# Writing out the loop over groups of tokens in a fused attention and expert kernel

### Which function is being tuned?

```python
x = x + cross_attention_one_head(layernorm(x), ctx, ctx, mask0)      # 128 wide
x = x + fp4_ffn(layernorm(x))                # silu(gate)*up, 352 wide, blocks of 16 quantised
x = x + cross_attention_16_heads(layernorm(x), ctx, mask1)           # 16 heads of 64
t = layernorm(x)
gates = entmax_1_5(t @ Wr + br)              # 8 experts, all of them computed
h = relu(einsum('td,edf->etf', t, W1) + b1)  # 512 wide
x = x + einsum('etd,te->td', einsum('etf,efd->etd', h, W2) + b2, gates)
```

### What does the change do?

The engine loop over groups 2 to 15 becomes a Python loop, so that every pass is emitted as its own instructions and the value of every wait is a constant; the loop in which SyncE issues loads and stores is written out in the same way. The increments of `settled` and their semaphore go.

```diff
--- before.py
+++ after.py
@@ -229,7 +229,6 @@
         x_loaded, ctx_loaded = event("x_loaded", by=16), event("ctx_loaded", by=16)
         mask0_loaded, mask1_loaded = event("mask0_loaded", 2, by=16), event("mask1_loaded", by=16)
         stored = event("stored", by=16, carried=True)
-        settled = event("settled")
 
         cleared, const_set, ident_zero, ident_set = (
             event(n) for n in ("cleared", "const_set", "ident_zero", "ident_set"))
@@ -307,7 +306,7 @@
 
             body("BC", {"A": 0, "S": 0})
             body("SC", {"A": 1, "B": 0})
-            with eng.Fori(2, groups) as g:
+            for g in range(2, groups):
                 body("S", {"A": g, "B": g - 1, "C": g - 2})
             body("SA", {"B": groups - 1, "C": groups - 2})
             body("SAB", {"C": groups - 1})
@@ -316,10 +315,6 @@
 
             return isinstance(g, int) and g == groups - 1
 
-        def settle(eng):
-
-
-            eng.sem_inc(settled.semaphore, 1)
 
         def wide(v, n):
 
@@ -373,28 +368,23 @@
             def prefetch(g):
 
                 sp.wait_ge(*kept_at(g - 1, "pv0"))
-                settle(sp)
                 sp.dma_start(x_in[:, :, :], x_g[g]).then_inc(x_loaded.semaphore, 16)
                 sp.wait_ge(ctx_lo_done.semaphore, ctx_lo_done.at(g - 1, 1))
-                settle(sp)
                 sp.wait_ge(*kept_at(g - 1, "v0"))
                 sp.wait_ge(*kept_at(g - 1, "s0"))
-                settle(sp)
                 sp.dma_start(ct[:, :], ctx_g[g]).then_inc(ctx_loaded.semaphore, 16)
                 sp.dma_start(mask0_s[0:SEQ, :, 0:SEQ], mask0_g[g, 0]).then_inc(mask0_loaded.semaphore, 16)
                 sp.dma_start(mask0_s[SEQ:P, :, SEQ:P], mask0_g[g, 1]).then_inc(mask0_loaded.semaphore, 16)
                 sp.wait_ge(mask1_done.semaphore, mask1_done.at(g - 1, 1))
-                settle(sp)
                 sp.dma_start(mask1_u[:, :], mask1_g[g].partition_broadcast(P)).then_inc(mask1_loaded.semaphore, 16)
 
             def store(g):
                 sp.wait_ge(gated.semaphore, gated.at(g, EXPERTS))
-                settle(sp)
                 sp.dma_start(out_g[g], acc).then_inc(stored.semaphore, 16)
 
             prefetch(1)
             prefetch(2)
-            with sp.Fori(2, groups - 1) as g:
+            for g in range(2, groups - 1):
                 store(g - 2)
                 prefetch(g + 1)
             for g in range(groups - 3, groups):
@@ -819,7 +809,6 @@
                 dve.wait_ge(logit_kept.semaphore, logit_kept.at(g, 1))
                 done(dve.scalar_tensor_tensor(logit[:, :, :], logit[:, :, :], ALPHA_M1,
                                               repeated(br_half[:, :], TILES), ALU.mult, ALU.add))
-                settle(dve)
                 for t in range(TILES):
                     i = dve.max(ranked[:, t, :], logit[:, t, :])
                 done(i)
@@ -1038,7 +1027,6 @@
                 pe.wait_ge(*kept_at(g, last, (hp,)))
                 dst, done = room("s1", (hp,))
                 pe.wait_ge(*free_at(g, "s1", (hp,)))
-                settle(pe)
                 for s in range(SEQS):
                     cols = slice(s * SEQ, (s + 1) * SEQ)
                     for rows in (slice(0, DH), slice(DH, P)):
```

### Where does the old version spend its time?

The page is one execution under the profiler, slowest core; times in us unless marked ns, Lnnn a source line. Parts: engine busy times, 40 slices in busy tenths (PEclk is TensorE's granted clock), DMA queues, the critical chain, the costliest instruction groups (busy, mean ns, idle before and its releaser), DMA issues. The chain is left out here.

```text
span 2062.9 us, 44938 instructions
## 1 busy us (share of the span) xinstructions
PE 1861.5 (90%) x16315; PEld 1633.5 (79%) x16315; DVE 1409.6 (68%) x4046; ACT 1027.8 (50%) x1832; POOL 377.7 (18%) x326
## 2 busy tenths in 40 slices
PE   5489999899989999899999998999999999999988
PEld 4378888787878878788887888878788887878878
DVE  6777777666776667677676776767677666776651
ACT  3264546445464554545545464454545435464443
POOL 2102111121211212021121111212021121211213
PEclk8799999999999999999999999999999999999999
DMA  4000000000000000000000000000000000000000
GB/s 163 15 15 1 6 16 2 21 1 7 15 2 20 1 21 1 2 20 1 21 1 7 15 2 20 1 21 1 2 20 1 21 1 7 15 2 6 1 6 6
DMA packets 33369, 26.56 MB, mean 13 GB/s; under 512 B 10416, under 2 KB 30192, under 8 KB 32880
## 3 DMA queue, kind: packets, MB, share of 16 engines
q1 hardware_dynamic: 33136, 23.38, 3.8%
HBM read 19.18 MB, written 4.19 MB: 11 GB/s over the span
## 5 line engine op out<-in xcount | busy, mean ns | idle before, releaser
L1108 PEld LDWEIGHTS ybank<-w2s,ht 128*128 128x128 f32 x4096 | 544.2, 194 | 54.4 <-ACT ht L573 7.1
L573 ACT ACTIVATE ht<-hbank,b1s 128x512 f32<-128x512 f32 x512 | 352.1, 688 | 471.5 <-PE hbank L894 467.1
L1108 PE MATMUL ybank<-w2s,ht 128*128 128x128 f32 x4096 | 549.1, 278 | 1.2 <-ACT ht L573 0.2
L459 POOL TENSOR_TENSOR setup_area<-setup_area,gates 128x512 f32<-128x512 f32 x128 | 136.1, 1063 | 1368.4 <-DVE setup_area L869 1368.4
L892 PE MATMUL hbank<-x_hi,w_hi 128*128 128x512 f32 x512 | 246.3, 481 | 36.2 <-issue 36.2
L893 PE MATMUL hbank<-x_lo,w_hi 128*128 128x512 f32 x512 | 207.1, 405 | 0.0
L894 PE MATMUL hbank<-x_hi,w_lo 128*128 128x512 f32 x512 | 206.3, 403 | 0.0
L483 ACT ACTIVATE p1t<-bank 64x512 f32<-64x512 f32 x256 | 151.8, 593 | 82.6 <-PE bank L1054 79.4
L463 POOL TENSOR_TENSOR setup_area<-setup_area 128x512 f32<-128x512 f32 x128 | 163.2, 1275 | 11.2 <-POOL setup_area L459 2.2
L786 DVE TENSOR_TENSOR s<-bank,mask_s 128x512 f32<-128x512 f32 x128 | 88.4, 691 | 99.4 <-PE bank L1045 99.4
L1066 PE MATMUL bank<-p1t,v 128*64 128x128 f32 x2048 | 140.5, 279 | 12.8 <-ACT p1t L483 12.7
(11 more groups left out here) (188 smaller groups left out, 3327.1 us busy)
## 6 DMA issues: line engine op xcount, KB each, us to landing
x_in<-in_x SPq DMA_DIRECT2D x16, 256.0 KB, 2.8
ct<-in_ctx_t SPq DMA_DIRECT2D x16, 256.0 KB, 3.1
out<-setup_area SPq DMA_DIRECT2D x16, 256.0 KB, 3.9
mask_s<-in_mask SPq DMA_DIRECT2D x32, 64.0 KB, 2.6
w2s<-in_w SPq DMA_DIRECT2D x1, 2048.0 KB, 10.4
setup_area<-in_w SPq DMA_DIRECT2D x1, 2048.0 KB, 9.9
mask_u<-in_mask SPq DMA_DIRECT2D x16, 64.0 KB, 3.0
v<-in_wkv_t SPq DMA_DIRECT2D x1, 512.0 KB, 5.2
```

What stands on the lines that cost most here:

```text
L459: pool.tensor_tensor(y, y, wide(gates[:, :, e], D), ALU.mult).then_inc(y_weighed.semaphore, 1)
L573: act.activation(ht[:, n % HT_SLOTS, :], hbank[:, n % 2, :], ACT.Relu, bias=b1s[:, n:n + 1])\
L1108: mm = pe.matmul(ybank[:, e % 2, tok(t)], ht[:, (n - 1) % HT_SLOTS, tok(t)], w2s[:, n - 1, :], start=(f == 0 and t == 0), stop=(f == FC - ...
```

### What were the times without the change?

| | before |
|---|---|
| time, median of 3 runs | 2062.45 us (2059.56 to 2063.1) |
| the profiled execution's own time | 2064.74 us |
| its span | 2062.9 us |
| TensorE products busy | 1861.5 us (90%) |
| TensorE weight loads busy | 1633.5 us (79%) |
| VectorE busy | 1409.6 us (68%) |
| ScalarE busy | 1027.8 us (50%) |
| GpSimd busy | 377.7 us (18%) |
| instructions | 44938 |
| mean granted clock of TensorE | 0.971 |

### What did the forecast say?

TensorE was taken to set the time, busy for 90% of the span the loop covers. The sum was 2062.45 - 36.2 (gaps at the jumps) - 3 (handshakes) = 2023 us, range 2010 to 2036.

### Did it help?

Faster: a run takes 3.5% less time than it did.

The kernel with the loop written out takes 1990.72 us (median of 4 runs, 1988.87 to 1991.86) against 2062.18 us before (four runs too), a ratio of 0.9654 with a 95% interval from 0.9637 to 0.967: 71 us faster, where 39 were forecast. The profiled execution has a span of 1987.1 us against 2062.9.

A forecast was written before the change was run, and what follows sets the result against it.

The forecast's parts named there:

- The gap of 36.2 us: TensorE idle before the first tail-expert product opening the loop body, 13 gaps of 2.78 us; all 36.2 us would go.
- 3 us of handshakes: Handshakes elsewhere than at the loop's jumps: a gain of 0 to 10 us, likeliest 3.
- Waits on constants and the dropped increments: Constant wait values and removed increments in the loop would be worth little.
- the step from one transpose of scores to the next: On TensorE, 4.23 us in already written-out group 1 and 4.23 us inside the loop.
- The layer norm behind VectorE's own jump: Layer norm on VectorE starts 2.3 us earlier, so the turn behind the three tail experts finds it ready.
- Code loading: Instruction queue stays at 2.54 MB for 44938 instructions, 57 bytes each, as the loop's body was already loaded anew each time.

### Why was the prediction right in its direction and too small by nearly half?

The main cause of the measured 71 us is TensorE's jump back at the end of each of the loop's passes. It left TensorE idle for 2.8 us while the code at the target was loaded, and time at 1.2 GHz followed. Kept with a hint that announces its target, the same jump costs almost nothing: the kernel took 2003.5 us, 59 of the 71 us, with nothing else changed.

The prediction added up 36.2 us for the gaps at the jumps and 3 us for waits and increments, and gave 2023 us.

- **The gap of 36.2 us would go, and lies on the path.** Right. TensorE's waits held 36.2 us in 13 gaps with no releaser before, and none after. With TensorE alone written out the kernel took 2001.9 us; with all but TensorE written out it took 2054.7 us, and the gaps were there as before (35.2 us).
- **The sum held the gap and 3 us of handshakes, and nothing for the clock.** This is the step that failed. TensorE's busy time fell by 26.7 us for the same 16315 products. Before, the granted clock stood at 0.50, or 1.2 GHz, behind 6 of the 13 jumps and behind 10 of the loop's 14 waits for the feed-forward's gate products, and there one and the same product of an expert took 0.63 us in place of 0.39. After the change no such stretch is left between 200 us and the last group. The page had a mean clock of 0.971, and its slices of some 50 us showed nine tenths or more all along the loop, so the low stretches had to be looked for in windows of a few microseconds around a gap. In straight code with a stall of 9.6 us put in each of 13 passes, the busy time rose by 20.5 us with no jump at all: idle time comes first, the lower clock after it.
- **Waits on constants and the dropped increments would be worth 0 to 10 us, likeliest 3, because the step from one transpose of scores to the next took 4.23 us in the written-out group 1 and in the loop alike.** Too small: they are the rest, about 13 us of idle time in the spans. The comparison was blind to the increments, since the written-out group 1 of the kernel before had them too. After the change the step takes 4.14 us in both. So the register costs TensorE nothing there and the increment 0.09 us; idle time ahead of the score products, which the prediction took to be hidden, fell by 5.8 us. The other part is VectorE's chain of routing steps ahead of the gate products. TensorE waited 1.46 us for it in the written-out group 1 and 1.94 us in the loop, and 1.35 us after: in this loop register work cost 0.48 us in each pass, and increments 0.11. It is no fixed price of a register: with seven passes in each turn of the loop, registers and increments kept, the same wait was 1.53 to 1.94 us. Over the span it fell by 8.2 us.
- **The layer norm behind VectorE's own jump would be ready in time.** Right. With the loop kept on VectorE and TensorE written out, VectorE still stood still for 30.4 us at its jumps, and TensorE never waited for the layer norm behind them.
- **Code loading would stay as it is, at 57 bytes an instruction.** Right for the straight code: no gap of its own appeared. The working was not: the queue's 2.54 MB follow TensorE's code, not that of all engines (2.13 MB with TensorE alone written out, as after the whole change, and 2.54 MB with all but TensorE written out). And the prediction saw that each pass was loaded anew but did not conclude that the gap was this loading. Before, in each of the 13 jumps a 16 KB packet of instructions began 0.9 to 1.6 us after the branch, and the branch took 3.3 to 3.9 us. The Trainium skill (Runtime: NRT & Kernel Launch, Instruction fetch mechanics) has the rule: code is fetched ahead in sequence only, and a taken branch to a target that is not at hand waits for its fetch. The traces agree on the wait; the hint is beyond the rule, since with the target announced the branch took 0.34 to 0.40 us.
- **The range, 2010 to 2036 us, was too high.** The gap alone gives 2026 us; with 26.7 us of clock and 13 us of handshakes it would have been about 1986, near the measured 1990.7.

What stays open is why the lower clock followed 10 of the 14 waits for the gate products before. Their length does not settle it: at 1.9 to 2.0 us, the same wait was followed by time at 1.2 GHz in 4 of 14 groups with TensorE written out alone, in 2 of 14 with the hint, and in 1 of 15 where the routing was made longer in the written-out kernel. These are counts of one execution each. What the three kernels have in common is that TensorE's jump gaps are gone. A jump earlier in the same pass is not needed either: in the kernel before, the first pass of the loop had a low stretch behind this wait with no jump taken yet. The Trainium skill (TensorE: Matmul & The Clock Gate, HAM oscillation — how this bites in real kernels) says that idle gaps of the array cost more than their own length, through the clock. The traces here agree, with 36.2 us of gaps and 25.9 us of busy time going together when the hint was added.

### What carries over to other kernels?

Where the engine that sets the time idles at the top of each pass for no reason that the profile shows, suspect the code at the jump's target, and price the gap with the granted clock behind it: here 36 us of gaps were worth 59. A hint for that one branch gave 59 of the 71 us that writing out the whole loop gave, and seven passes per turn of the loop gave 57. A comparison of written-out with looped code inside one trace prices only what differs between the two, so list what they share before calling it free.

### What did the runs show of the hardware that was not expected?

- A loop's closing branch took 3.3 to 3.9 us on TensorE, and 0.34 to 0.40 us with a hint at the top of the pass. VectorE's branch is recorded with 0.06 us, yet its first instruction behind each jump still came 2.3 us late (30.3 us in 13); in the kernel before an 8 KB packet of instructions on another queue, q14, began 1.0 us after each of these 13 branches.
- A loop loaded more code than its written-out form: TensorE's queue moved 155 packets with 13 jumps, 143 with the jumps hinted, 135 with one jump and 130 with none.
- An increment of a semaphore on TensorE cost 0.09 us between products, with nobody waiting for it; 70 of them in a row left the array idle for 9.6 us, or about 0.14 us each.
- A wait of 1.9 to 2.0 us was followed by time at 1.2 GHz in some passes and not in others of one and the same kernel.
